# Cross network: first layer unsplit in fp32, ring of five banks, rotations through DRAM

### Which function is being tuned?

```python
def _L0_rec_ref(inputs, f0, f1, f2):
    filters = [f0, f1, f2]
    x0 = inputs                  # (batch, 39, 16)
    xk = inputs
    outs = []
    for W in filters:            # (39*39, 128), (128*39, 128), (128*39, 128)
        b, f, d = x0.shape
        g = xk.shape[1]
        z = jnp.einsum('bfd,bgd->bfgd', x0, xk).reshape(b, f * g, d)
        cur = jnp.einsum('bpd,pm->bmd', z, W)
        outs.append(cur)
        xk = cur
    return jnp.sum(jnp.concatenate(outs, axis=1), axis=-1)
...
h = jnp.concatenate([z, dense_ctx], axis=1)
h = jnp.maximum(h @ W_top1 + b_top1, 0.0)
h = jnp.maximum(h @ W_top2 + b_top2, 0.0)
y = h @ W_top3
```

### Which lines change?

Layer 0 now makes one fp32 product for a chunk in place of three fp32r ones: the high and low parts, their buffers and ScalarE's and VectorE's splitting are gone, VectorE writes the product into SBUF (three buffers), and its PSUM bank becomes the fifth bank of the ring. TensorE takes a chunk seven slots after VectorE's slot for it (before: six, with the split in between). The rotated copies are made by one store of the transposed quad to DRAM and seven loads from it, in place of twenty copies inside SBUF. The embeddings are permuted by quads (four pieces) in place of whole groups. The three memsets go from GpSimd to VectorE, gathers read their indices without a copy, the first group's indices are loaded ahead of the others', and the first weights are split bank by bank. A group's gathers are spread over 13 tiles (11 to 15 and 0 to 7) in place of 15.

```diff
-RING = 4
+RING = 5
...
-T_AT, XT_AT = -14, -12
+T_AT, XT_AT = -16, -14
 Z_AT = [-4 + 4 * c for c in range(CHUNKS)]
-HI_AT = [at + 2 for at in Z_AT]
-LO_AT = [at + 4 for at in Z_AT]
-L0_AT = [at + 6 for at in Z_AT]
-X1H_AT, X1L_AT, S0_AT = L0_AT[-1] + 1, L0_AT[-1] + 3, L0_AT[-1] + 6
+L0_AT = [at + 7 for at in Z_AT]
+X1H_AT, X1L_AT, S0_AT = L0_AT[-1] + 1, L0_AT[-1] + 2, L0_AT[-1] + 4
...
-XP_SLOT = 95
-GATHER_TILE, GATHER_TILES = 10, 15
+XP0_AT = [XT_AT - QSLOTS + 1 + k for k in range(QUADS - 1)]
+XP_SLOT = [94 + 4 * q for q in range(QUADS)]
+
+GATHER_LAST, GATHER_FROM = 8, 11
+GATHER_TILES = GATHER_LAST + TILES - GATHER_FROM
...
-        z_hi = sb("z_hi", [RPC * F, 2, COLS], F32R)
-        z_lo = sb("z_lo", [RPC * F, 2, COLS], F32R)
+        z = sb("z", [RPC * F, 3, COLS])
...
+        xt_rows = nc.dram_tensor("xt_rows", (2 * F, COLS), FP32).ap()
...
-        z_ps = pb("z_ps", [P, COLS])
...
                 sp.wait_ge(xt_copied, n + 1)
                 reach(sp, z_ready, CHUNKS * n)
-                for r in range(ROT):
-                    c, k = divmod(r, RPC)
-                    sp.dma_start(x_rot[F * k:F * (k + 1), c, :], xt[r:r + F, :]).then_inc(rot_in[c], 16)
+                sp.dma_start(xt_rows, xt[:]).then_inc(xt_rows_in, 16)
+                sp.wait_ge(xt_rows_in, 16 * (n + 1))
+                for c in range(CHUNKS):
+                    stretches = bass.AP(tensor=xt_rows.tensor, offset=xt_rows.offset + RPC * c * COLS,
+                                        ap=[[COLS, slabs_of(c)], [COLS, F], [1, COLS]])
+                    sp.dma_start(x_rot[0:rows_of(c), c, :], stretches).then_inc(rot_in[c], 16)
...
         def _(pool):
-            pool.memset(xp[:, :, :, XW - 1:XW], 1.0).then_inc(zeroed, 1)
-            pool.memset(dense_t[:], 0.0).then_inc(zeroed, 1)
-            pool.memset(wt1_sb[:, 3, :], 0.0).then_inc(zeroed, 1)
...
-                pe.wait_ge(z_hi_ready, CHUNKS * n + c + 1)
-                pe.wait_ge(z_lo_ready, CHUNKS * n + c + 1)
-                rows, k = rows_of(c), (CHUNKS * q + c) % 2
-                terms = ((v_hi, z_hi), (v_lo, z_hi), (v_hi, z_lo))
-                for i, (v, zz) in enumerate(terms):
-                    last = pe.matmul(x1_ps[:], v[0:rows, c, :], zz[0:rows, k, :],
-                                     start=(c == 0 and i == 0), stop=(c == CHUNKS - 1 and i == 2))
-                last.then_inc(l0_done, 1)
+                rows = rows_of(c)
+                pe.wait_ge(z_ready, CHUNKS * n + c + 1)
+                pe.matmul(x1_ps[:], v_sb[0:rows, c, :], z[0:rows, (CHUNKS * n + c) % 3, :],
+                          start=(c == 0), stop=(c == CHUNKS - 1)).then_inc(l0_done, 1)
...
-                    act.activation(z_hi[0:rows, k, :], z_ps[0:rows, :], ACT.Copy).then_inc(z_hi_ready, 1)
...
+                act.activation(xp[:, g % 2, TQ * q:TQ * (q + 1), 0:RPC * F].rearrange("p d (r f) -> p d r f", f=F),
+                               xg[:].rearrange("p (f d) -> p d f", d=D)[:, TQ * q:TQ * (q + 1), :].unsqueeze(2).broadcast_to([P, TQ, RPC, F]),
                                ACT.Copy).then_inc(xp_ready, 1)
...
-                    dve.tensor_tensor(z_lo[0:rows, k, :], z_ps[0:rows, :], z_hi[0:rows, k, :].bitcast(FP32),
-                                      ALU.subtract).then_inc(z_lo_ready, 1)
...
-                    dve.wait_ge(rot_in[c], slabs_of(c) * 16 * (n + 1))
-                    reach(dve, z_lo_ready, CHUNKS * n + c)
-                    dve.tensor_tensor(z_ps[0:rows, :], a_ps[0:rows, :], x_rot[0:rows, c, :],
+                    dve.wait_ge(rot_in[c], 16 * (n + 1))
+                    reach(dve, l0_done, CHUNKS * n + c - 2)
+                    dve.tensor_tensor(z[0:rows, (CHUNKS * n + c) % 3, :], a_ps[0:rows, :], x_rot[0:rows, c, :],
                                       ALU.mult).then_inc(z_ready, 1)
...
+            dve.memset(xp[:, :, :, XW - 1:XW], 1.0).then_inc(zeroed, 1)
+            dve.memset(dense_t[:], 0.0).then_inc(zeroed, 1)
+            dve.memset(wt1_sb[:, 3, :], 0.0).then_inc(zeroed, 1)
```

### What did one profiled run look like?

How to read it: one execution, slowest core, us unless ns; L and a number is a source line. 1 busy time by engine, 2 the same in 40 slices (tenths; PEclk the granted TensorE clock), 3 DMA queues, 4 the chain that set the end, 5 groups by cost and what they waited for, 6 DMA issues and landing times.

```text
span 1456.8 us, 22338 instructions
## 1 busy us (share of the span) xinstructions
PE 1291.1 (89%) x5952; PEld 1011.5 (69%) x5952; DVE 1181.9 (81%) x3638; ACT 809.1 (56%) x2426; POOL 981.3 (67%) x962
## 2 busy tenths in 40 slices
PE   0078888999999999999999999999999999999997
PEld 0056666776877778676877778677787768777776
DVE  3069999988888887988889887988889888888860
ACT  1135565656456655566556664566555664566542
POOL 7647777776777776776777776777667764554540
PEclk9999999999999999999999999999999999999998
DMA  8221131213121130213212131212312131211200
GB/s 251 68 74 48 50 75 41 54 33 66 43 61 47 48 77 19 53 40 71 55 50 58 36 66 27 61 48 56 70 35 53 33 70 45 58 46 45 34 1 15
DMA packets 107464, 79.47 MB, mean 55 GB/s; under 512 B 52778, under 2 KB 79404, under 8 KB 107260
## 3 DMA queue, kind: packets, MB, share of 16 engines
q1 hardware_dynamic: 96090, 72.91, 19.5%
q0 software_dynamic: 9984, 2.58, 1.9%
q10 hardware_dynamic: 1264, 2.56, 0.6%
HBM read 15.84 MB, written 5.74 MB: 15 GB/s over the span
## 4 chain that ended last, share of the span: by engine, by line
PE 56%; DVE 30%; issue 8%; POOL 3%; ACT 2%; SPq 1%; DMA 1%; DVEq 0%; ACTq 0%; POOLq 0%
PE u_ps L445 34%; DVE parts L694 19%; PE x_ps L420 10%; DVE z_lo L628 5%; PE post_ps L469 4%; PE post_ps L462 3%; POOL xg L365 3%; DVE parts L690 2%; PE post_ps L478 2%; DVE z_ps L637 1%; PE a_ps L406 1%; PE post_ps L486 1%; SPq L301 1%; DVE s_quad L650 1%; ACT xp L537 1%
## 5 line engine op out<-in xcount | busy, mean ns | idle before, releaser
L694 DVE SCALAR_TENSOR_TENSOR parts<-u_ps,xp,parts 128x128 f32<-128x128 f32 x2816 | 782.9, 342 | 127.8 <-PE u_ps L445 122.9
L257 POOL TENSOR_TENSOR parts<-parts 128x1024 f32<-128x1024 f32 x508 | 618.8, 1218 | 326.3 <-ACT parts L609 215.7
L609 ACT ACTIVATE parts<-u_ps,xp 128x128 f32<-128x128 f32 x1920 | 553.2, 370 | 424.9 <-PE u_ps L445 423.8
L445 PE MATMUL u_ps<-w_hi,x_hi 128*128 128x512 f32 (+1 forms) x1280 | 550.8, 430 | 12.7 <-DVE parts L694 5.5
L445 PE MATMUL u_ps<-w_hi,x_lo 128*128 128x512 f32 (+1 forms) x1280 | 500.2, 391 | 0.0
L445 PE MATMUL u_ps<-w_lo,x_hi 128*128 128x512 f32 (+1 forms) x1280 | 499.7, 390 | 0.0
L365 POOL DMA_INDIRECT xg<-tbl,ids_sb x312 | 301.9, 968 | 90.7 <-issue 71.1
L445 PEld LDWEIGHTS u_ps<-w_hi,x_hi 128*128 128x128 f32 x1280 | 241.9, 189 | 86.6 <-DVE parts L694 27.3
L445 PEld LDWEIGHTS u_ps<-w_hi,x_lo 128*128 128x128 f32 x1280 | 241.3, 188 | 53.4
L445 PEld LDWEIGHTS u_ps<-w_lo,x_hi 128*128 128x128 f32 x1280 | 242.4, 189 | 46.4
L552 ACT ACTIVATE z_hi<-z_ps 117x512 fp32r<-117x512 f32 (+1 forms) x224 | 135.1, 603 | 130.9 <-DVE z_ps L637 128.7
(11 more groups left out here) (53 smaller groups left out, 590.1 us busy)
## 6 DMA issues: line engine op xcount, KB each, us to landing
x_rot<-xt SPq DMA_DIRECT2D x640, 78.0 KB
x2r<-x SPq DMA_DIRECT2D x256, 32.0 KB
xg<-tbl,ids_sb POOLq DMA_INDIRECT x312
w_twice<-L_rec_f SPq DMA_DIRECT2D x4, 760.5 KB
x_rows<-xp SPq DMA_DIRECT2D x8, 320.0 KB, 3.9
blk<-x_rows SPq DMA_DIRECT2D x128, 20.0 KB
wt_sb<-W_top SPq DMA_DIRECT2D x1, 768.0 KB, 14.0
x<-w_twice SPq DMA_DIRECT2D x4, 136.5 KB
```

Of the source, the lines that this page charges most:

```text
L257: eng.tensor_tensor(s[:, to:to + count], s[:, to:to + count], s[:, of:of + count], ALU.add).then_inc(add_step, 1)
L445: last = pe.matmul(out, x1[:, q % 2, r * P:(r + 1) * P], w[:, cols], start=(k == 0), stop=(k == 2))
L609: act.activation(parts[:, i % 2, features_of(True, i, u) + k, :], u_ps[s % RING][:, k * M:(k + 1) * M], ACT.Copy, scale=xp[:, j % 2, i, f: ...
L694: dve.scalar_tensor_tensor(acc, prod, x0, acc, ALU.mult, ALU.add).then_inc(dve_part, 1)
```

### How long did it take before?

| what | value |
| --- | --- |
| time, median of 3 runs | 1458.15 us (1457.61 to 1458.96) |
| the profiled execution's own time, and its span | 1458.6 us, 1456.8 us |
| TensorE granted clock, mean | 0.995 of full speed |
| busy: TensorE, VectorE, ScalarE, GpSimd | 1291.1, 1181.9, 809.1, 981.3 us |
| chain that ended last | TensorE 56%, VectorE 30%, issue 8%, GpSimd 3% |
| gathers of group 0 on GpSimd, one to the next | 1.25 us (5.00, 6.25, 7.50 ... by the chain) |
| layer 1 begins, last bank's VectorE work ends | 95.89 us, 1418.66 us |

### What was predicted before the run?

TensorE was taken as the loop's longest engine, with GpSimd binding group 0 and the tiles between. From 1458 us, 45 off the loop and 14 off the start gave 1399, lowered to 1394 us, range 1365 to 1428.

### Faster or slower?

The edit saved 5.0% of the run time.

The changed kernel takes 1385.19 us (median of 4 runs, 1384.67 to 1388.24) against 1458.1: a ratio of 0.9504, 95% interval 0.9487 to 0.952, faster by 73 us.

What follows compares the result with a forecast made beforehand.

Steps and rivals of the forecast that it cites:

- the loop: Stretch of layer-1 banks with layer 0 between: forecast 1277 us, 45 less than the 1322 it was taken to last.
- the start: Before layer 1: eight DMA issues for twenty and a quarter's permute bring the loop forward 12 to 15 us, 14 in the sum.
- The tail: After the loop: its 40 us were to stay unchanged.
- The chunk's price: TensorE, layer 0: an fp32 chunk of 512 columns estimated at 0.85 us, 0.15 more than before, 33 us over 217 chunks.
- GpSimd's limit: Gathers and sums take 9.2 us a tile against TensorE's 8.4, binding group 0 and the tiles between: about 33 us.
- The waits of the loop: Time in the loop above TensorE's own work: about 33 us from GpSimd and 35 from ring and rotations.
- a floor of 1209: TensorE's pure loop work after the change: about 1175 us plus 33 for fp32 chunks, about 1209 us.
- the 35 us allowed for ring and rotations: In the loop: waits for the ring and for rotated copies, put at 35 us.
- The loop's begin: Where layer 1 starts in the old kernel: taken as 95.9 us, with a loop of 1322 us.
- The strongest way to the other side: DRAM round trip arrives after VectorE's slot, 31 quads each lose 4 us more: about 1475 us; chance of slower 0.05.
- the sum of 1399: Whole kernel: 1458 less 45 for the loop and 14 for the start; lowered to 1394 us as the waits seemed generous.

### Why was the prediction right, and where its terms were off?

It said 1394 us, 1365 to 1428; the kernel takes 1385.2. Direction and mechanism held, the sizes of the two terms did not: the loop was to get 45 us shorter and got 73.5 shorter (1328.2 to 1254.7 us), the start was to come 14 us earlier and came 0.5 earlier. The tail stayed, as it said (39.8 and 39.6 us after the last bank's start).

**The main cause.** The kernel got faster because TensorE reaches layer 0's product later in its order than the ring lets it run ahead of VectorE, so it no longer stops there for VectorE's last step. Shown by runs from both sides: in the old kernel, with the split and all its work kept, moving the three products from six to nine slots behind VectorE's product (five behind the low part, with a ring of four) alone gave 1407.8 us, 50 of the 73; in the new kernel, moving the product from seven slots behind to two, with ring and work as they are, gave 1499.5 us. TensorE's recorded waits for VectorE at layer 0 follow: 77.7 us before, 17.1 after, 10.8 with the distance alone, 111.8 with two slots.

**What the fp32 product adds.** With layer 0 unsplit and seven slots behind, and nothing else of the change, the old kernel took 1386.9 us: all of the gain within its interval, 21 us under the split kernel at a safe distance. The recorded waits point to VectorE's lighter load: weight loads waited 80.2 us for VectorE to free a bank in the split kernel at a safe distance and 27.1 in the unsplit one. ScalarE lost its part of the split too (135 us of busy time before), and no run separates the two. Load alone is no main cause: with 152 us of VectorE instructions (119 us of busy time) put back into the new kernel, where nobody waits for them, it took 9.6 us more.

**The chunk's price** was right: 0.85 us estimated from fp32 products of 320 columns, 0.86 measured. So layer 0 in fp32 costs TensorE some 35 us more (217 chunks at 0.16), and the kernel still gains 21 over the split at a safe distance; the waits at layer 0 themselves go by the distance, without it.

**GpSimd's limit** was right: gathers and sums of a tile were put at 9.2 us (the terms named add up to 9.1) against 8.4 of TensorE's, and in the new trace the tiles with gathers and little closing work come 9.28 us apart with GpSimd waiting for no engine. The groups in between take some 158 us against some 154 that TensorE's own work adds up to (by starts: 160 banks 109 us, 28 chunks 24, transposes 2, closing work 19). Over six groups that is 24 us, and group 0 without closing work took 144.4 us against some 135 where the copies in SBUF were put back; so the loss is about the 33 us forecast, if all of it is GpSimd's, which was not tried alone.

**The waits of the loop** were put too high, 68 us over a floor of 1209. The loop took 1254.7 us from first to last bank, so about 46. If GpSimd's share was about as forecast, the 35 us allowed for ring and rotations were the generous part.

**The loop's begin** was misread. The prediction put it at 95.9 us, where a run of layer-1 products stands in the chain; the first bank started at 88.8. The loop before was 1328 us, not 1322.

**The start** was the step that failed. The prediction took eight DMA issues in place of twenty, and an earlier quarter of the permute, as 12 to 15 us; layer 1 began at 88.3 us instead of 88.8. TensorE's first transposes did come 9.5 us earlier (54.0 against 63.5), but the permute is only 2.4 of them (0.99 us for a quarter, 3.36 for the whole). The other 7.1 are the last gather's earlier landing (52.8 against 59.9): the gathers began 2 us earlier, and none was held up as one was before, for some 5 us, while VectorE split all the first weights in one instruction. The rotation through DRAM then took all of it back: its seven chunks were there after 27.3 us, where twenty copies needed 17.5 in the run with the copies put back (the 81.3 us that the prediction took for the end in the old kernel is the sixth chunk). The number of issues was the wrong measure for the loads: they move the same bytes, the queue spent 13.6 us issuing seven of them, and chunks arrived some 3.4 us apart instead of 2.3 (by the starts of VectorE's products). The 2.3 are the three issues of 0.78 us that a chunk's copies take; the 3.4 are a load's 117 packets of 84 ns, three at a time. With the copies in SBUF put back, the rest of the change kept, layer 1 began at 78.6 us and the kernel took 1362.7 us.

**The strongest way to the other side**, the trip through DRAM arriving late, was real but at the start and in the first two groups and not in every quad: it cost 22.5 us in all. (Its price does not follow from its terms: 31 quads at 4 us on top of 1394 are 1518 us, and what would bring that to 1475 beside "GpSimd binding" is not worked out.) With a fifth bank worth 12 us beside it, the rest of the change (permutes by quads, gathers in 13 tiles, memsets, weights by banks) gave some 12 us if the parts add up (1385.2 - 1386.9 = -12 + 22.5 - 12); these were not run one by one.

So the total came out near in part by luck: a start that gave 13.5 us less than forecast and a loop that gave 28.5 more offset each other, and the 5 us that were taken off the sum of 1399 went the right way.

### What carries over to other kernels?

When two engines walk one list of slots through a ring, look at how far a product that needs the other engine's result stands behind that result, and compare it with the ring. Here two slots were too few with a ring of four and with one of five; five slots with a ring of four, and seven with four or five, were enough, and nothing between was tried. Changing that one number was worth 50 us of 1458. Check this distance before making the other engine's work shorter. Fewer DMA issues are not a shorter transfer: eight issues took 27.3 us here and twenty 17.5 for the same rotation, so time the landing of the last piece before counting on a gain.

### What did the runs show of the hardware that was not expected?

Loads from DRAM with an outer dimension of three (three slabs of 39 rows of 2 KB each, 234 KB) were slower than three SBUF copies of 39 rows: over the first rotation the 16 DMA engines were busy 26% at 76 GB/s against 40% at 107 GB/s, gathers included in both. The first three loads were issued in 0.7 to 0.8 us each, the next ones in 1.7, 3.1 and 3.5 us, so that the issues came down to about the pace of the landings, 3.4 us.

The Trainium skill, page "DMA: Bandwidth & Descriptors", section "Why a DMA increments its semaphore by 16 and not by 1", says that a DMA is spread over the largest number of engines, up to 16, that divides the slowest dimension of both sides. By that rule (an estimate) these loads, with 3 and 117, run on three engines and the copies, with 39 and 39, on thirteen. The trace agrees: between 58 and 83 us the loads' packets of 2 KB ran exactly three at a time for some 17 of the 25 us, while of the copies' packets up to fifteen ran at once. One packet took the same time in both, 84 ns in the loads and 88 in the copies (median), and 117 packets of 84 ns by three give 3.3 us, near the 3.4 from one load to the next. So by this trace the spread made the loads slow, and not DRAM; that a load with another order of dimensions would be faster was not tried.

A GpSimd gather that was issued while VectorE subtracted all the first weights in one instruction of 5.36 us, with both inputs in SBUF, took 6.03 us in place of 0.95 and ended 0.82 us after that instruction. In the two runs of the old kernel with layer 0 changed alone the gather took 5.4 and 5.2 us and ended the same 0.82 us after it. With the subtraction cut into ten pieces of 0.69 us that read one input from PSUM, no gather of the first group took longer than 1.1 us. Which of the two, the length or the inputs, matters was not tried.
